# A fused polynomial-graph kernel: x projected in pairs, both parts of a strip in one lane, a late difference formed by TensorE

### What is the reference?

```python
def _laplacian(A):
    d = jnp.sum(A, axis=-1)
    dinv = 1.0 / jnp.sqrt(d)
    return A * dinv[:, None] * dinv[None, :]

def _poly(A, theta):            # theta has 2 entries
    t = jax.nn.sigmoid(theta)
    P = jnp.eye(A.shape[-1])
    seg = P
    for i in range(theta.shape[0]):
        seg = seg @ A
        P = P + seg * t[i]
    return P

S = _laplacian(_poly(_laplacian(adj), theta))
rank = jnp.argsort(jnp.argsort(-S, axis=-1), axis=-1)
S = S * jnp.where(rank < 4, 1.0, 0.0)          # the four largest of each row
x = layernorm(x + (S @ x) @ W.T + b)           # over the 64 columns, eps 1e-5
```

### What does the change do?

x is laid out on the host as 128 rows, the upper 64 for the first half of its rows and the lower 64 for the second, with a block-diagonal W of 128 by 128; one product then projects two tiles, and there are six (four, then two) in place of eleven. GpSimd lays the high and low parts of the transposed 10-row strip (16 columns each) side by side (`both`), so that one pass with RH on lane 2 makes two of the three terms in different rows of PSUM; the low rows are copied out, moved by two transfers onto the high rows and added there. The other lanes share the freed room: lane 3 now takes 450 columns of two strips. The 128-row gather is used for the short tile too. At the end, TensorE forms the difference `late - kept` in PSUM, by a product with the identity and one with its negative, in place of a VectorE subtraction and a transpose; 24 small products are put ahead of it.

```diff
+    KEEP_UP = 24
...
-    SIDE = N // 4
-    MAIN = N - SIDE
-    STRIPS = [(r, min(r + STRIP, LAST)) for r in range(0, LAST, STRIP)]
+    MAIN = 904
+    SIDE = N - MAIN
+    REST = 2 * STRIP
+    SLIP = 16
...
+    HY = T // 2 + 1
+    Y_CUTS = (4, 6)
...
-        xt_sb = prod[0:C, 0, :]
-        y_sb = prod[:, 1, 0:T * C]
-        wt_sb = prod[0:C, 2, 0:C]
+        xt_sb = prod[:, 0, 0:HY * P]
+        y_sb = prod[:, 1, 0:2 * HY * C]
+        wt_sb = prod[:, 2, 0:2 * C]
...
+        slip = RT[:, 11:22, 0:2 * P].bitcast(fp32)
+
+        def both(k):
+
+            place = RT[:, 10, k * STRIP:(k + 1) * STRIP] if k < 8 else RT[:, 1, (k - 4) * STRIP:(k - 3) * STRIP]
+            return place
...
+            pool.wait_ge(rt_ready, QS - 1)
+            for k in range(T - 1):
+                for h in range(2):
+                    nc.gpsimd.tensor_copy(both(k)[:, h * SLIP:(h + 1) * SLIP],
+                                          RT[:, h * BH + k, (T - 1) * P + REST:(T - 1) * P + REST + SLIP]
+                                          ).then_inc(both_ready, 1)
+            nc.gpsimd.tensor_scalar(minus[:, :], ident[:, :], -1.0, None, ALU.mult).then_inc(identf_ready, 1)
...
-                nc.scalar.activation(prod[0:m, s, 0:MAIN], acc[0:m, g, 0:MAIN], ACT.Copy, scale=t1s[0:m, :])
-                for n, (r0, r1) in enumerate(STRIPS):
-                    side = slice(3 * STRIP, 3 * STRIP + r1 - r0)
-                    done = nc.scalar.activation(prod[r0:r1, s, MAIN:N], acc[side, g, n * BANK:n * BANK + SIDE],
-                                                ACT.Copy, scale=t1s[side, :])
-                done.then_inc(prod_ready, 1)
+                nc.scalar.activation(prod[0:REST, s, 0:MAIN], acc[0:REST, g, 0:MAIN], ACT.Copy, scale=t1s[0:REST, :])
+                for r in range(2):
+                    own, side = slice(r * STRIP, (r + 1) * STRIP), slice(3 * STRIP, 4 * STRIP)
+                    nc.scalar.activation(prod[own, s, MAIN:N], acc[side, g, r * BANK:r * BANK + SIDE],
+                                         ACT.Copy, scale=t1s[side, :])
+                own = slice(REST, REST + STRIP)
+                nc.scalar.activation(prod[own, s, :], acc[own, g, 0:N], ACT.Copy, scale=t1s[own, :]).then_inc(prod_ready, 1)
+                act.wait_ge(prod_ready, q + 1)
+                act.dma_start(slip[REST:LAST, 0:10, :],
+                              prod[REST + SLIP:LAST + SLIP, s, 0:10 * P].rearrange("p (b c) -> p b c", c=P)
+                              ).then_inc(slip_landed, 16)
+                act.dma_start(slip[REST:LAST, 10, 0:N - 10 * P], prod[REST + SLIP:LAST + SLIP, s, 10 * P:N]).then_inc(slip_landed, 16)
...
-            dve.wait_ge(y_ready, T)
-            nc.vector.tensor_copy(y_sb[:, 0:(T - 1) * C], y_acc[:, 0:(T - 1) * C]).then_inc(y_copied, 1)
-            nc.vector.tensor_copy(y_sb[0:LAST, (T - 1) * C:T * C], y_acc[0:LAST, (T - 1) * C:T * C]).then_inc(y_copied, 1)
+            dve.wait_ge(y_ready, HY)
+            nc.vector.tensor_copy(y_sb.rearrange("p (h j c) -> p j h c", h=2, c=C),
+                                  y_acc.rearrange("p (j h c) -> p j h c", h=2, c=C)).then_inc(y_copied, 1)
...
+                    if q == QS:
+                        dve.wait_ge(slip_landed, 32)
+                        part = prod[REST:LAST, q % SLOTS, 0:10 * P].rearrange("p (b c) -> p b c", c=P)
+                        nc.vector.tensor_tensor(part, part, slip[REST:LAST, 0:10, :], ALU.add)
+                        part = prod[REST:LAST, q % SLOTS, 10 * P:N]
+                        then(nc.vector.tensor_tensor(part, part, slip[REST:LAST, 10, 0:N - 10 * P], ALU.add))
...
-            then(nc.vector.max(sel[:, :], late[:, RUN - P:RUN + 8]))
+            nc.vector.max(sel[:, :], late[:, RUN - P:RUN + 8]).then_inc(late_ready, 1)
+            dve.wait_ge(late_ready, 1)
             then(nc.vector.memset(sel[:, TOPK:8], BIG))
-            then(nc.vector.match_replace(kept, sel[:, :], late[:, 0:RUN], 0.0))
-            for h in range(2):
-                a, z_ = LATE + 2 * P * h, LATE + 2 * P * (h + 1)
-                nc.vector.tensor_tensor(kept[:, a:z_], late[:, a:z_], kept[:, a:z_], ALU.subtract).then_inc(kept_ready, 1)
+            nc.vector.match_replace(kept, sel[:, :], late[:, 0:RUN], 0.0).then_inc(kept_ready, 1)
+            dve.wait_ge(kept_ready, 1)
...
-            def project(tiles):
-
-                for t in tiles:
-                    m = rows(t)
-                    nc.tensor.matmul(y_acc[0:m, t * C:(t + 1) * C], xt_sb[:, t * P:t * P + m], wt_sb,
+            def project(pairs):
+
+                for j in pairs:
+                    nc.tensor.matmul(y_acc[:, j * 2 * C:(j + 1) * 2 * C], xt_sb[:, j * P:(j + 1) * P], wt_sb,
...
-            project(range(Y_CUTS[1], T))
...
+                first, final = k == 0, k == ORDER[-1]
+
+                def whole(n, r, a, z_):
                     rows_k, block_k, moving = terms[n]
-                    r0, r1 = STRIPS[r]
-                    return nc.tensor.matmul(acc[lane * STRIP:lane * STRIP + r1 - r0, 0, to:to + z_ - a],
-                                            RT[0:rows_k, block_k, (T - 1) * P + r0:(T - 1) * P + r1],
-                                            moving[0:rows_k, k, a:z_],
-                                            start=k == 0 and n == 0, stop=k == ORDER[-1] and n == len(terms) - 1)
-
-                for n in range(len(terms)):
-                    for r in range(3):
-                        piece(n, r, r, 0, 0, BANK)
-                    piece(n, 3, 0, 0, MAIN, N)
-                    piece(n, 3, 1, BANK, MAIN, N)
-                    for r in range(3):
-                        piece(n, r, r, BANK, BANK, MAIN)
-                    last = piece(n, 3, 2, 2 * BANK, MAIN, N)
-                return last
+                    at_row = (T - 1) * P + r * STRIP
+                    nc.tensor.matmul(acc[r * STRIP:(r + 1) * STRIP, 0, a:z_], RT[0:rows_k, block_k, at_row:at_row + STRIP],
+                                     moving[0:rows_k, k, a:z_], start=first and n == 0, stop=final and n == len(terms) - 1)
+
+                def side(n, r):
+                    rows_k, block_k, moving = terms[n]
+                    at_row = (T - 1) * P + r * STRIP
+                    return nc.tensor.matmul(acc[3 * STRIP:4 * STRIP, 0, r * BANK:r * BANK + SIDE],
+                                            RT[0:rows_k, block_k, at_row:at_row + STRIP], moving[0:rows_k, k, MAIN:N],
+                                            start=first and n == 0, stop=final and n == len(terms) - 1)
+
+                def rest(n, a, z_):
+                    rows_k, block_k, moving = terms[n]
+                    if k < T - 1 and n == 0:
+                        return nc.tensor.matmul(acc[REST:REST + STRIP, 0, a:z_], both(k), moving[:, k, a:z_],
+                                                start=first, stop=False)
+                    return nc.tensor.matmul(acc[REST:REST + SLIP, 0, a:z_],
+                                            RT[0:rows_k, block_k, (T - 1) * P + REST:(T - 1) * P + REST + SLIP],
+                                            moving[0:rows_k, k, a:z_], start=False, stop=final and n == 1)
+
+                if k == T - 1:
+                    for n in range(2):
+                        whole(n, 0, 0, BANK)
+                        whole(n, 1, 0, BANK)
+                        rest(n, 0, BANK)
+                        side(n, 0)
+                        side(n, 1)
+                        whole(n, 0, BANK, MAIN)
+                        whole(n, 1, BANK, MAIN)
+                        rest(n, BANK, 2 * BANK)
+                        last = rest(n, 2 * BANK, N)
+                    return last
+                whole(0, 0, 0, BANK)
+                whole(0, 1, 0, BANK)
+                rest(0, 0, BANK)
+                side(0, 0)
+                side(0, 1)
+                whole(0, 0, BANK, MAIN)
+                whole(0, 1, BANK, MAIN)
+                rest(0, BANK, 2 * BANK)
+                side(1, 0)
+                whole(1, 0, 0, BANK)
+                whole(1, 1, 0, BANK)
+                rest(0, 2 * BANK, N)
+                side(1, 1)
+                rest(1, 0, BANK)
+                whole(1, 0, BANK, MAIN)
+                whole(1, 1, BANK, MAIN)
+                side(2, 0)
+                whole(2, 0, 0, BANK)
+                whole(2, 1, 0, BANK)
+                rest(1, BANK, 2 * BANK)
+                side(2, 1)
+                whole(2, 0, BANK, MAIN)
+                whole(2, 1, BANK, MAIN)
+                return rest(1, 2 * BANK, N)
...
-            pe.wait_ge(identf_ready, 1)
-            for h in range(2):
-                pe.wait_ge(kept_ready, h + 1)
-                for b_ in range(2 * h, 2 * h + 2):
-                    done = nc.tensor.transpose(late_tp[h][:, b_ - 2 * h, :], kept[:, LATE + b_ * P:LATE + (b_ + 1) * P],
-                                               identf[:, :])
-                done.then_inc(late_tp_ready, 1)
```

(67 more changed lines are left out.)

### Where does the old version spend its time?

How to read it: one execution, slowest core, us unless ns; L and a number is a source line. 1 busy time by engine, 2 the same in 40 slices (tenths; PEclk the granted TensorE clock), 3 DMA queues, 4 the chain that set the end, 5 groups by cost and what they waited for, 6 DMA issues and landing times.

```text
span 220.0 us, 3703 instructions
## 1 busy us (share of the span) xinstructions
PE 211.5 (96%) x1406; PEld 117.8 (54%) x1406; DVE 163.1 (74%) x291; ACT 50.6 (23%) x68; POOL 77.5 (35%) x87
## 2 busy tenths in 40 slices
PE   7999999999999999999999999999999999999943
PEld 6765555545555555555555555555478645546633
DVE  2877987199906999199999999997069086099893
ACT  4687897222002000002200020200020451000001
POOL 4437598101000000008648466474203304506330
PEclk9999999999999999999999999999999999999995
DMA  6999973599939500600101010010100100101010
GB/s 200 374 410 345 229 130 85 162 184 203 188 79 236 101 0 0 171 19 12 24 12 29 18 19 19 12 24 21 15 0 15 21 0 13 12 0 24 17 27 6
DMA packets 34280, 19.00 MB, mean 86 GB/s; under 512 B 31470, under 2 KB 31478, under 8 KB 34266
## 3 DMA queue, kind: packets, MB, share of 16 engines
q1 hardware_dynamic: 31134, 16.69, 30.5%
q0 software_dynamic: 1536, 1.40, 3.5%
q10 hardware_dynamic: 1596, 0.73, 1.2%
HBM read 11.67 MB, written 0.71 MB: 56 GB/s over the span
## 4 chain that ended last, share of the span: by engine, by line
PE 85%; DVE 10%; DMA 2%; issue 1%; ACT 1%; DVEq 0%
PE acc L750 75%; PE acc L828 6%; DMA A<-adj_dram 2%; DVE prod L602 2%; PE tp L738 1%; DVE row_b L622 1%; DVE prod L672 1%; PE acc L871 1%; PE acc L764 1%; DVE idx L609 1%; DVE prod L596 1%; DVE top L651 1%; DVE tops L679 1%; ACT RT L355 0%; PE acc L864 0%
## 5 line engine op out<-in xcount | busy, mean ns | idle before, releaser
L750 PE MATMUL acc<-RH,RT 128*128 128x512 f16 (+3 forms) x651 | 143.4, 348 | 0.1
L750 PEld LDWEIGHTS acc<-RH,RT 128*128 (+1 forms) x651 | 62.8, 98 | 58.3 <-issue 0.6
L323 POOL DMA_INDIRECT row_b<-y_scratch,idx x44 | 52.0, 1182 | 103.6 <-DVE idx L609 90.4
L750 PE MATMUL acc<-RL,RT 128*128 128x512 f16 (+4 forms) x341 | 85.5, 347 | 0.0
L750 PEld LDWEIGHTS acc<-RL,RT 128*128 (+3 forms) x341 | 33.0, 97 | 30.4
L586 DVE SCALAR_TENSOR_TENSOR prod<-A,c,prod 128x1354 f32<-128x1354 f32 (+1 forms) x9 | 14.5, 1610 | 14.6 <-ACT prod L397 8.3
L397 ACT ACTIVATE prod<-acc,t1s 128x1354 f32<-128x1354 f32 x8 | 11.1, 1385 | 58.9 <-PE acc L750 38.8
L602 DVE TENSOR_TENSOR prod<-prod,row_a 128x1354 f32<-128x1354 f32 (+5 forms) x14 | 17.7, 1267 | 5.6 <-DMA row_a<-col_scratch 5.1
L546 DVE SCALAR_TENSOR_TENSOR row_a<-A,row_b 128x1354 bf16<-128x1354 f32 (+1 forms) x11 | 16.5, 1563 | 7.2 <-DMA row_b<-col_scratch 7.2
L483 DVE SCALAR_TENSOR_TENSOR RL<-A,rdS,RH 128x1354 f16<-128x1354 f32 (+1 forms) x11 | 18.2, 1655 | 3.8 <-ACT RH L340 3.3
L546 DVE SCALAR_TENSOR_TENSOR row_b<-A,row_a 128x1354 bf16<-128x1354 f32 (+1 forms) x11 | 16.5, 1569 | 4.6 <-DMA row_a<-col_scratch 4.6
(11 more groups left out here) (107 smaller groups left out, 104.5 us busy)
## 6 DMA issues: line engine op xcount, KB each, us to landing
A<-adj_dram SPq DMA_DIRECT2D x8, 677.0 KB, 10.9
row_a<-col_scratch SPq DMA_DIRECT2D x2, 677.0 KB, 4.3
row_b<-y_scratch,idx POOLq DMA_INDIRECT x44, 2.6
row_b<-col_scratch SPq DMA_DIRECT2D x1, 677.0 KB, 4.8
A<-adj_dram SPq DMA_DIRECT2D x2, 320.0 KB, 4.6
A<-adj_dram ACTq DMA_DIRECT2D x1, 357.0 KB, 3.9
A<-adj_dram SPq DMA_DIRECT2D x1, 357.0 KB, 5.7
prod<-xt_dram SPq DMA_DIRECT2D x1, 338.5 KB, 4.8
```

The costliest lines, as they stand in the source:

```text
L323: pool.indirect_dma_start(z[0:m, q % 2, k, :], None, y_dram[:, :], bass.IndirectOffsetOnAxis(ap=idx[0:m, q % 2, k:k + 1], axis=0)).then_in ...
L750: last = nc.tensor.matmul(acc[0:m, place, to:to + z_ - a], RT[0:rows_k, block_k, bass.ds(i * P, m)], moving[0:rows_k, k, a:z_], start=k == ...
```

### How long did it take before?

| | before |
|---|---|
| median of three runs | 221.35 us |
| the profiled execution's own time | 221.85 us |
| its span in the profile | 220.0 us |
| TensorE (PE) busy | 211.5 us, 96% |
| VectorE (DVE) busy | 163.1 us, 74% |
| ScalarE (ACT) busy | 50.6 us, 23% |
| GpSimd (POOL) busy | 77.5 us, 35% |
| chain that ended last | PE 85%, DVE 10%, DMA 2% |

### Did it help?

Faster: a run takes 1.7% less time than it did.

The changed kernel takes 218.05 us (median of four runs, 217.85 to 218.24) against 221.59 us for the kernel before beside it (221.31 to 222.24). The ratio is 0.983, 95% interval 0.9805 to 0.985: about 3.5 us faster. The profiled execution took 218.24 us, with a span of 216.3 us against 220.0 us. One run is left out of all that follows, of the kernel with eleven projections put back: it took 227.49 us at a mean granted clock of 0.967, where the other four took 219.62 to 220.36 us.

What follows compares the result with a forecast made beforehand. TensorE was taken to bound the kernel, almost without a break from 8.4 to 192.1 us. Savings of 0.8 (projections), 1.1 (strips) and 0.9 us (tail) sum to 2.8: 221.35 - 2.8 = 218.55 us, predicted as 218.5, range 217.5 to 219.9.

Steps and rivals of the forecast that it cites:

- TensorE time removed before the tail comes off the end: Whole kernel: TensorE time removed before 192.1 us shortens the end, as long as nothing else becomes last to arrive.
- The projections were to save 0.8 us: Early projections: two later groups, 1.03 and 0.72 us, become two pairs of 0.52 to 0.85 us; 0.4 to 1.2 saved.
- The strips were to go from 13.88 to 12.74 us: Strips of the 74-row tile: fullest lane goes from 32,512 columns to 29,832 at the same rate, 1.1 us saved.
- The stall of unequal pieces at the head of TensorE's queue: Strips: two stalls of a 512-column piece in each of ten blocks cost some 4 us, ending near 222.7; slower 0.03.
- The longer hand-over after the strips: After the strips: ScalarE copy 0.8 us longer, two transfers, two adds; some 3 to 4 us more VectorE work fits.
- The tail was to save 0.9 us: Tail: a 0.4 us subtraction leaves, last sums go from 1.94 to about 1.0 us, second products pay double instructions.

### Why was the prediction right, and which of its terms were mis-sized?

The forecast was 218.5 us (217.5 to 219.9), 2.8 us faster; measured was 218.05 us against 221.59 us, 3.5 us faster (3.66 us in the profiled executions). The main cause: the end hangs on TensorE, since VectorE's work on the last tile starts only when TensorE has its products ready, and all three parts of the change took work or half-clock time out of TensorE's chain, 1.46 us in the stretch with the projections, 1.13 us in the strips and 1.13 us in the tail. With one part put back alone, the stretch it belongs to grew by 1.39 us (projections), 1.13 us (strips) and 1.36 us (tail), and the kernel took 219.83, 219.45 and 219.57 us.

- **"TensorE time removed before the tail comes off the end": right.** The run of full products between the projections and the strips took 136.83 us in both kernels, and from the strips' end to the last MAX8 passed 37.93 us before and 37.92 us after. What was saved early arrived whole.
- **The projections were to save 0.8 us, between 0.4 and 1.2: this term was mis-sized.** Its stretch became 1.46 us shorter, and putting eleven projections back cost 1.39 us (1.25 us against three other kernels with six projections). The step that failed was the guess that an fp32 instruction with twice the moving columns might take some 0.21 us in place of 0.13, so that the first group would run past the ScalarE copy it hides under. Eight instructions of 64 by 64 took 1.10 us and eight of 128 by 128 took 1.11 us; the first group stayed hidden, and only the number of instructions in the chain counted (1.75 us before, 0.50 us after).
- **The strips were to go from 13.88 to 12.74 us: right.** They took 12.75 us. Counting the columns of the fullest lane at the rate measured before was enough. The stall of unequal pieces at the head of TensorE's queue, the strongest way to a slower kernel, did not come.
- **The longer hand-over after the strips was to cost nothing: right.** VectorE's part after the strips grew by 3.9 us, and it still waited 2.71 us for TensorE. With the strips put back alone, TensorE's work after them took the same 36.90 us.
- **The tail was to save 0.9 us: right in its mechanism, with one term mis-sized.** It saved 1.13 us. The sum was a subtraction of 0.4 us, 0.94 us at the sums, and against them the doubled instructions of the second products, for which it leaves some 0.4 us. Measured in the same order: the second products began 1.35 us after the last MAX8 began, where the transposes had begun after 1.83 us (0.48 us saved); from there to the sums passed 1.21 us against 0.99 us (0.22 us lost); and from the sums' start to the add passed 1.19 us against 2.05 us (0.86 us saved). So the mis-sized term is the price, 0.22 us. Most of the gain is the clock: with VectorE subtracting again but the 24 filler products kept, the sums took 1.07 us and the tail (the time from the start of the last MAX8 to the start of the add that takes the last sums) 3.93 us, 0.94 us less than the 4.87 us of the kernel before. The difference on TensorE is worth 0.18 us. Its second half of products had to wait for the first half, which ended 0.28 us after VectorE's replacement (210.55 against 210.27 us).

On the clock, the Trainium skill says ("TensorE: Matmul & The Clock Gate", "What's actually happening") that the default state is throttled and activity releases the throttle. The trace agrees: in the two kernels in which TensorE stood idle for 2.86 us ahead of the transposes, the clock was at 0.50 while the sums ran; in those in which it stood idle for 1.42 and 1.47 us, it stayed at 1.00 through the sums. The 24 products are not needed for the clock once the difference is on TensorE: with them left out the tail took 3.78 us against 3.75, since the early products alone cut the idle time to 1.47 us. That kernel took 218.29 us, 0.24 us more than the changed one, of which 0.03 us lie in the tail. With neither the tail took 5.11 us. The two do not hold the clock equally well. With filler alone it fell some 0.2 us after the sums had ended, and the longest of that kernel's four runs (219.63 us against 218.56 us profiled, mean clock 0.990 against 0.992) suggests a fall within them. With the early products alone it stayed at 1.00 for over 3 us after the sums had ended at 212.81 us.

### What carries over to other kernels?

Compare two traces by the time between marks that both have, and not by busy time: TensorE's busy time fell by 0.7 us while 3.7 us were saved. Where small fp32 products stand in the chain, count instructions and not columns, and put two halves of the rows into one product with a block-diagonal operand. Before a last short burst on TensorE, look for useful products to bring forward into the idle time ahead of it; filler is the second choice. Read from the table how long after the burst the clock falls, since a fall just behind it means that the burst was held with little to spare.

### What did the runs show of the hardware that was not expected?

- An fp32 product with a 128-column stationary operand took 0.14 us an instruction in a run of eight, whether 64 rows and 64 moving columns (1.10 us) or 128 and 128 (1.11 us), at full clock. The Trainium skill ("TensorE: Matmul & The Clock Gate", "LDWEIGHTS (loading the stationary operand)") says that a weight load takes the same time for 32 rows as for 128 and that its columns matter. The fp32 loads agree: with 128 columns they were recorded at 187 ns for 64 rows (kernel before) and 192 ns for 128 rows (changed kernel), and the two loads of 74 columns in the kernel before at 143 ns. The fp16 loads do not: in the changed kernel they took 96 ns for 32 columns and 90 ns for 16, against 98 ns for 128, and there the measurement decides. That the load sets the pace of the fp32 products would fit, but is argued and not shown: only one product in the kernel before had fewer than 128 columns.
- The kernel before varies more between its runs than the changed one. In seven runs its span was 219.3 to 220.7 us with mean granted clocks of 0.992 to 0.984, the longer spans mostly at the lower clock; the changed kernel's four spans were 216.0 to 216.3 us at 0.997 to 1.000. In the kernel before the clock was 0.83 in the stretch in which the transposes began, and with the whole tail put back it had fallen ahead of them (5.11 against 4.87 us). So part of the scatter is likely the moment at which the clock falls in the tail. If it falls nowhere else, a mean clock of 0.992 over 219.3 us means some 3.5 us at 0.50, a fall at about 215.8 us, when most or all of the last sums were done (they began at 214.38 us in the profiled run), and 0.986 over 220.0 us (the profiled run) a fall at about 213.8 us, where the table has it between 213 and 214 us. These are estimates. The 1.13 us saved in the tail are those of that one run, and are likely fewer in the shorter ones.
- The way to the first product varied by 0.3 us between kernels whose start is alike (8.48, 8.51, 8.54, 8.56 and 8.77 us), which is why the parts are compared by stretches and not by medians.
